# A mixer and mixture-of-experts kernel: gain rows landed once and copied by ScalarE, and another order of SyncE's step

### Which function is being tuned?

```python
mod = (_silu(L0_c) @ L0_wmod).reshape(16, 6, 1, -1)
sa, ca, ga, sb, cb, gb = (mod[:, i] for i in range(6))
ga = (2 * (ga >= 0) - 1) * jnp.maximum(jnp.abs(ga), 0.25)
gb = (2 * (gb >= 0) - 1) * jnp.maximum(jnp.abs(gb), 0.25)
h = _layernorm(x) * (1 + ca) + sa            # x: 16 x 512 x 256
x = x + ga * attn(h)                         # projections, causal convolutions of 4 taps, gated scan, output projection
h = _layernorm(x) * (1 + cb) + sb
x = x + gb * ffn(h)
# ffn: rn = layernorm(h) * gamma + beta; probs = softmax(rn @ gate.T); top 2 of 8 experts;
#      out = sum over both of probs * (gelu(h @ w1[e].T) @ w2[e].T),  w1: 8 x 512 x 256, w2: 8 x 256 x 512
```

### Which lines change?

The `gb` row of a sequence is loaded into a buffer of its own, `mod_gb`, of 256 words in each partition. ScalarE copies it into the four row groups of the sequence's buffer (`gains`), behind the copies of `w_stage` in its step; for the last sequence, behind the first tanh of the next step. GpSimd's scatter waits for that copy (`gain_ok`) and no longer for the load. SyncE's step goes: next x; store of x and load of `gb` for c; `ga` row; `cs` rows; expert weights. The load of `gb` waits for the copy of the sequence before, and no longer for a scatter. The buffers `h2` move up by 256 words.

```diff
--- before.py
+++ after.py
@@ -40,7 +40,7 @@
 EXPERT_WORDS = 8320
 STAGE = (M * E * F + FC * E * C) // B
 HW = TAPS + T
-SPARE_AT = 12064
+SPARE_AT = 12320
 ARENA = 16000
 S = 64.0
 S2 = S * S
@@ -400,6 +400,7 @@
         mixer_end = at[0]
         mod_ga = place(at, [C])
         mod_cs = place(at, [2, C])
+        mod_gb = place(at, [C])
         h2_tsb = place(at, [M, T])
         w_stage = place(at, [STAGE])
         dead_end = at[0]
@@ -457,7 +458,7 @@
         assert at[0] <= dead_end
         table_dve, table_ok, padding_ok, padded = map(sem, ("table_dve", "table_ok", "padding_ok", "padded"))
         zeroed, free_ok = sem("zeroed"), sem("free_ok")
-        last_gain = sem("last_gain")
+        gain_ok = count("gain_ok", 1)
         last_scaled, last_shifted = sem("last_scaled"), sem("last_shifted")
 
         dve_settled, pool_settled = sem("dve_settled"), sem("pool_settled")
@@ -536,46 +537,32 @@
                         sp.dma_start(X[:, bass.ds((t + 3) * J, J), :],
                                      x[bass.ds((t + 3) * T, T), :].rearrange("(j p) c -> p j c", p=P)
                                      ).then_inc(x_in.sem, 16)
+
+                    if has(c):
+                        x1_ok.wait(sp, c)
+                        sp.dma_start(out[bass.ds(c * T, T), :].rearrange("(j p) c -> p j c", p=P),
+                                     X[:, bass.ds(c * J, J), :]).then_inc(stored, 16)
+                        gain_ok.wait(sp, c - 1)
+                        gain_in.wait(sp, c - 1)
+                        sp.dma_start(mod_gb, mod_rows[bass.ds(c, 1), 3 * C:4 * C].to_broadcast([P, C])
+                                     ).then_inc(gain_in.sem, 16)
                     if has(a):
-
-                        stage_lo.wait(sp, b)
-                        stage_in.wait(sp, b)
-                        sp.dma_start(w_stage, w12[bass.ds(a * P, P), :]).then_inc(stage_in.sem, 16)
                         attn_ok.wait(sp, b)
                         ga_in.wait(sp, b)
                         sp.dma_start(mod_ga, mod_rows[bass.ds(a, 1), 0:C].to_broadcast([P, C])
                                      ).then_inc(ga_in.sem, 16)
-
-                    def scale_rows():
+                    if has(b):
 
                         h2_ok.wait(sp, b - 1)
                         cs_in.wait(sp, b - 1)
                         sp.dma_start(mod_cs.rearrange("p q c -> p (q c)"),
                                      mod_rows[bass.ds(b, 1), C:3 * C].to_broadcast([P, 2 * C])
                                      ).then_inc(cs_in.sem, 16)
-
-                    def gain_rows(rows, k, signal):
-
-                        sp.dma_start(rows[:, :, GAIN:ROW],
-                                     mod_rows[bass.ds(k, 1), 3 * C:4 * C].unsqueeze(1).to_broadcast([P, J, C])
-                                     ).then_inc(signal, 16)
-
-                    if has(b):
-                        scale_rows()
-                    if has(c):
-                        x1_ok.wait(sp, c)
-                        sp.dma_start(out[bass.ds(c * T, T), :].rearrange("(j p) c -> p j c", p=P),
-                                     X[:, bass.ds(c * J, J), :]).then_inc(stored, 16)
-                        if not final(c):
-                            wait_scattered(sp, c - 2, 1 - s)
-                            gain_in.wait(sp, c - 1)
-                            if isinstance(c, int) and c == 1:
-                                sp.wait_ge(spare_out, 16 * 6)
-                            gain_rows(h2[1 - s], c, gain_in.sem)
-                    if final(b):
-                        u_lo.wait(sp, b)
-                        ssq_ok.wait(sp, b)
-                        gain_rows(h2_last, b, last_gain)
+                    if has(a):
+
+                        stage_lo.wait(sp, b)
+                        stage_in.wait(sp, b)
+                        sp.dma_start(w_stage, w12[bass.ds(a * P, P), :]).then_inc(stage_in.sem, 16)
 
                 sp.dma_start(X[:, J:2 * J, :], x[T:2 * T, :].rearrange("(j p) c -> p j c", p=P)
                              ).then_inc(x_in.sem, 16)
@@ -651,10 +638,7 @@
                         slot_ok.wait(pool, d)
                         tagged.wait(pool, d)
                         prob_ok.wait(pool, d)
-                        if final(d):
-                            pool.wait_ge(last_gain, 16)
-                        else:
-                            gain_in.wait(pool, d)
+                        gain_ok.wait(pool, d)
                         settle()
                         scatter(buffer, pieces)
 
@@ -729,6 +713,12 @@
                         nc.scalar.activation(rows[:, j, 0:C], flat(X[:, bass.ds(k * J + j, 1), :]), ACT.Identity,
                                              scale=r2[:, j:j + 1], bias=off2[:, j:j + 1]).then_inc(normed2.sem, 1)
 
+                    def gains():
+
+                        gain_in.wait(act, c)
+                        nc.scalar.activation(rows_of(c, 1 - s)[:, :, GAIN:ROW], mod_gb.unsqueeze(1).to_broadcast([P, J, C]),
+                                             ACT.Copy).then_inc(gain_ok.sem, 1)
+
                     def silu_g(m):
                         projected.wait(act, b, 2 * M + m + 1)
                         u_lo.wait(act, b - 1)
@@ -760,6 +750,8 @@
                     if has(d):
                         spread_ok.wait(act, d)
                         nc.scalar.activation(flat(spread), flat(spread), ACT.Tanh, scale=0.5).then_inc(tanh_s.sem, 1)
+                    if final(c):
+                        gains()
                     if has(b):
                         for m in range(M):
                             silu_g(m)
@@ -790,6 +782,8 @@
                         nc.scalar.activation(WEH[:, bass.ds(b * STAGE, STAGE)], w_stage, ACT.Copy,
                                              scale=S).then_inc(stage_scaled.sem, 1)
                         nc.scalar.activation(w_stage, w_stage, ACT.Copy, scale=S).then_inc(stage_scaled.sem, 1)
+                    if has(c) and not final(c):
+                        gains()
                     if has(a):
                         tanh(0)
                         silu(0)
```

### What did one profiled run look like?

One profiled execution on the slowest core, in us unless ns is written; L12 is line 12 of the kernel. 1 busy time (PEld: TensorE's weight loads), 2 busy tenths in 40 slices (PEclk: granted clock), 3 DMA queues, 4 the chain that ended last, 5 costly groups with the idle time before them and its releaser, 6 DMA issues. The chain is left out here.

```text
span 1009.7 us, 24352 instructions
## 1 busy us (share of the span) xinstructions
PE 845.1 (84%) x6272; PEld 631.4 (63%) x6273; DVE 727.7 (72%) x2252; ACT 406.1 (40%) x721; POOL 530.4 (53%) x418
## 2 busy tenths in 40 slices
PE   4699969779797887979754059999999999999995
PEld 3355545445455454535434048998899999999984
DVE  4669968778788787878667436767677777777674
ACT  3266645455555555556332022332233333332321
POOL 1034555765567655666444605655565555555555
PEclk9799989889999899989875579999999999999998
DMA  4511356444544345534455646777777777777675
GB/s 147 155 30 53 119 151 161 141 117 151 161 156 143 119 151 161 148 131 119 120 141 189 251 156 130 141 141 136 140 145 134 150 132 146 136 146 133 133 136 68
DMA packets 108462, 139.22 MB, mean 138 GB/s; under 512 B 10240, under 2 KB 93440, under 8 KB 108432
## 3 DMA queue, kind: packets, MB, share of 16 engines
q1 hardware_dynamic: 57344, 65.41, 25.2%
q0 software_dynamic: 30688, 52.45, 24.5%
q10 hardware_dynamic: 20400, 21.02, 6.9%
HBM read 72.15 MB, written 66.69 MB: 138 GB/s over the span
## 5 line engine op out<-in xcount | busy, mean ns | idle before, releaser
L1349 POOL DMA_INDIRECT out_x<-arena x142 | 227.9, 1605 | 199.9 <-DMA out_x<-arena 82.1
L646 POOL DMA_INDIRECT sorted_x<-arena x128 | 130.1, 1016 | 113.5 <-DMA arena<-mod_rows 65.7
L1491 PE MATMUL bank<-WEH,arena 128*128 x568 | 154.9, 273 | 0.7 <-DVE arena L1433 0.7
L1475 PE MATMUL bank<-arena,WEH 128*128 128x256 f16 x568 | 155.2, 273 | 0.0
L1476 PE MATMUL bank<-arena,WEH 128*128 128x256 f16 x568 | 155.3, 273 | 0.0
L1477 PE MATMUL bank<-arena,WEL 128*128 128x256 f16 x568 | 155.2, 273 | 0.0
L1493 PE MATMUL bank<-WEH,arena 128*128 x568 | 154.8, 273 | 0.0
L1492 PE MATMUL bank<-WEL,arena 128*128 x568 | 154.8, 273 | 0.0
L1389 ACT ACTIVATE arena<-bank 128x512 f32<-128x512 f32 x142 | 82.8, 597 | 116.8 <-PE bank L1477 93.6
L1379 ACT ACTIVATE arena<-bank 128x512 f16<-128x512 f32 x71 | 42.4, 597 | 187.0 <-PE bank L1462 187.0
L1179 PE MATMUL bank<-arena,WFH 128*128 128x512 f16 x256 | 102.6, 401 | 0.0
(11 more groups left out here) (202 smaller groups left out, 1908.6 us busy)
## 6 DMA issues: line engine op xcount, KB each, us to landing
arena<-sorted_x ACTq DMA_DIRECT2D x71, 260.0 KB
arena<-sorted_x SPq DMA_DIRECT2D x71, 256.0 KB
X<-in_x SPq DMA_DIRECT2D x16, 512.0 KB, 11.7
arena<-in_w SPq DMA_DIRECT2D x16, 512.0 KB, 3.9
out_x<-X SPq DMA_DIRECT2D x16, 512.0 KB, 6.9
arena<-mod_rows SPq DMA_DIRECT2D x16, 512.0 KB, 11.9
arena<-mod_rows SPq DMA_DIRECT2D x16, 256.0 KB, 5.2
sorted_x<-arena SPq DMA_DIRECT2D x5, 516.0 KB, 7.1
```

Source lines behind the costliest of these rows:

```text
L646: pool.indirect_dma_start(sorted_x, bass.IndirectOffsetOnAxis(ap=slots_b[s][:, i:i + 1], axis=0), buffer[:, i % J], None).then_inc(scatter ...
L1349: pool.indirect_dma_start(out, bass.IndirectOffsetOnAxis(ap=index[s][:, t:t + 1], axis=0), yo[s][:, t], None, compute_op=ALU.add).then_inc ...
L1475: nc.tensor.matmul(dst, WEH[:, cols], xh[s][:, m], start=m == 0, stop=False)
L1491: nc.tensor.matmul(dst, gh[r][:, f, tok], WEH[:, cols], start=f == 0, stop=False)
```

### What were the times without the change?

| what | before |
|---|---|
| time, median of 3 runs | 1012.14 us (1006.86 to 1016.0) |
| the profiled execution: its own time, its span | 1012.4 us, 1009.7 us |
| granted TensorE clock, mean of the span | 0.917 |
| busy TensorE, VectorE, GpSimd, ScalarE | 845.1, 727.7, 530.4, 406.1 us |
| 16 loads of `gb` rows (512 KB each), median from issue to landing | 11.9 us |
| 16 loads of `cs` rows (256 KB each) | 5.2 us |
| 16 loads of expert weights (512 KB each) | 3.9 us |

### Faster or slower?

Change in run time: -4.7%.

| what | before | after |
|---|---|---|
| time, median | 1012.73 us (4 runs) | 964.49 us (963.21 to 967.5, 4 runs) |
| ratio to before, 95% interval | | 0.9534 [0.9484, 0.9585] |
| span of the profiled execution | 1009.7 us | 961.5 us |
| granted TensorE clock, mean of the span | 0.917 | 0.935 |

The kernel became 48 us faster; 966 us were forecast. The span lost 48.2 us.

What follows compares the result with a forecast made beforehand. Steps of the first half were held by GpSimd's exposed wait for gain rows, with VectorE's work as the floor afterwards. 3.3 us less over 14 steps gives 46 us: 1012 - 46 = 966 us, range 946 to 988 us.

Steps and rivals of the forecast that it cites:

- The main cause: Mixer and routing: gain rows, issued only after SyncE's wait for the low weights, leave GpSimd idle 6.2 and 6.4 us.
- The exposed wait and its followers: Behind GpSimd's late shift of h2, TensorE waits 4.0 us and VectorE 2.7 us; a step loses 2.7 to 4.0 us.
- Over 14 steps: 46 us: First half, mixer and routing: 3.3 us less a step over 14 steps gives 46 us; experts untouched.
- In a quarter of the bytes: Gains' load: the row is issued a whole step ahead and in a quarter of the bytes, removing GpSimd's wait.
- The copy on ScalarE: One added 128x1024 copy, as large as one taking 1.05 us; mostly hidden, ScalarE being busy 28 of 55 us.
- The floor of a step: Mixer and routing: by VectorE's work a step can hardly fall under 26 to 27 us.
- the prediction's middle value: Mixer and routing: a step loses 3.3 us, the middle of 2.7 (VectorE's wait) to 4.0 us (TensorE's).
- The strongest way to the other side: Scatter's landing takes up GpSimd's gain, copy delays the tanh in 16 steps: 1029 us; chance of slower 0.03.

### Why was the prediction right?

**The main cause.** Before, SyncE issued the load of a sequence's gains at the very end of its step, behind the wait for the low weights, the low half of a part of the expert weights, which GpSimd makes near the end of its own step (L707). One step of the kernel before; L559 is the load of the gains, L613 the last instruction ahead of the scatter that needs them:

```profile
256.16 2.14 POOL L707 TENSOR_TENSOR WEL<-arena,WEH 128x1024 f32 x1
...
258.68 0.34 SPq L543 DMA_DIRECT2D arena<-in_w  x1
...
261.45 0.39 SPq L559 DMA_DIRECT2D arena<-mod_rows  x1
...
266.50 1.05 POOL L613 TENSOR_TENSOR arena<-arena,minus_half 128x4 f32<-128x4 f32 x1
```

The load lands 11.9 us after its issue (median), so more than half of its landing was exposed: GpSimd stood idle 65.7 us in 9 recorded waits of the 12 full steps, 7.3 us each, 5.5 us a step, and all that follows in its program (the shift of h2, which is an addition to the normalised rows, and the residual sum) came late for TensorE and VectorE. With SyncE's sequence alone changed, and the loads as large as before, the kernel took 963.45 us beside 964.58 us for the whole change and 1012.87 us for the kernel before on the same chip. With the gains' loads left out and SyncE's sequence that of before, a step took 28.6 us, against 32.1 before and 28.8 after. So the sequence is what made the gain, by taking the landing off GpSimd's path.

**The exposed wait and its followers** were read rightly: TensorE idle 4.0 us a step and VectorE 2.7 us behind the late shift of h2, so 2.7 to 4.0 us less a step, 3.3 in the middle. Measured: 3.4 us (32.1 to 28.8 us, mean of 12 steps). That it came so close is in part luck: the 4.0 and 2.7 us are means of the recorded waits; spread over the 12 full steps they are 3.6 and 2.2 us a step (43.5 and 25.8 us), and TensorE kept 0.9 us a step of its own (10.6 us). What brought the sum to 3.4 us is a term that the prediction did not have, TensorE's faster products. The 12 steps before and after (us, then busy TensorE, weight loads, VectorE, ScalarE, GpSimd, granted clock, DMA share, GB/s):

```profile
133.20:518.80 385.60, 317.52 (x1881) 190.59 (x1879) 306.33 (x1022) 201.86 (x364) 229.67 (x190) 0.90 0.48 141
...
132.20:477.20 345.00, 305.84 (x1877) 187.63 (x1875) 305.23 (x1022) 211.05 (x376) 230.49 (x190) 0.94 0.43 144
```

TensorE's idle time fell by 28.9 us, 2.4 us a step; its busy time fell by 11.7 us, 1.0 us a step, for nearly the same number of recorded products at a mean granted clock of 0.94 in place of 0.90.

**"Over 14 steps: 46 us"** came out as 48.2 us of span by other terms. Twelve full steps gave 40.6 us, and the start 1.0 us. The passage from the last full step to the experts gave 10.2 us, which the prediction didn't price by itself: there a normalisation waits for a scatter to land, and the time from the scatter's last issue to the normalisation fell from 9.3 to 4.2 us; and an idle time of GpSimd ahead of a scatter fell from 8.25 to 2.41 us. The passage, 73.5 us before and 63.3 after, took 62.6 and 62.0 us in the two traces with SyncE's sequence alone changed and, in the sequence of before, 65.0 us with the gains' loads left out and 65.9 us with them made smaller; so it hangs on that load, but what exactly had held up either place isn't shown. The expert half, whose program isn't touched, took 3.6 us longer (420.9 us against 417.3 us); in the six other traces with the change or a part of it, it took 418 to 424 us. Only one execution of the kernel before was traced, so whether the change has a part in this stays open.

**"In a quarter of the bytes"** was named as a reason beside the earlier issue. It isn't needed: with 512 KB a load, landing in 8.6 us, no scatter waited for the gains either. With the smaller load and the copy, but SyncE's sequence of before, the kernel took 988.71 us against 1017.42 us of before on that chip, about half of the gain: the landing stayed exposed and was only shorter, GpSimd still waiting 2.8 us a step for the copy behind it. That run also held ScalarE's normalisation behind the load, so it isn't the price of the bytes alone.

**The copy on ScalarE** was said to hide mostly; no cost of it can be measured. Made twice, it left the step at 28.8 us, and the kernel took 964.9 us.

**The floor of a step**, put at 26 to 27 us by VectorE's work, is reached in about every other step only, and there a little undercut (25.5 us). The windows of four neighbouring steps of the kernel after (us, then busy TensorE, weight loads, VectorE, ScalarE, GpSimd, granted clock, DMA share, GB/s):

```profile
220.60:246.10 25.50, 23.97 (x161) 15.02 (x159) 24.38 (x86) 17.84 (x32) 19.64 (x16) 1.00 0.40 134
246.10:277.70 31.60, 27.79 (x161) 16.95 (x160) 26.71 (x86) 18.11 (x32) 19.30 (x17) 0.89 0.45 153
277.70:304.00 26.30, 24.00 (x161) 14.97 (x159) 24.56 (x86) 17.69 (x32) 19.47 (x17) 1.00 0.43 140
304.00:335.90 31.90, 27.66 (x159) 16.89 (x158) 26.71 (x86) 18.10 (x32) 19.33 (x17) 0.89 0.44 146
```

In the short ones VectorE is busy 24.4 of 25.5 us, 96%. In the long ones its busy time is 2.2 us longer, which is one small sum that takes 2.34 us in place of 0.17 beside GpSimd's shift of h2 (last section). TensorE is busy 3.7 us longer at a lower mean clock, and both wait longer for the chain that begins with the scatter's landing: ScalarE's normalisation waits 7.4 and 7.7 us for it in the two long steps, 4.4 and 5.4 us in the short ones. The mean of the two kinds is what the prediction's middle value met; that there are two kinds it did not see.

**The strongest way to the other side**, that the landing of the scatters takes up what GpSimd gains and the copy stands on the path (1029 us), did not come: the normalisation's wait for that landing stayed as long, 6.4 us a step (77.3 us in the 12 full steps before, 77.1 us after), so the scatters land earlier by as much as the step shrinks.

### What carries over to other kernels?

A load that is issued last in a queue's step and needed early in the next one can expose most of its landing, as it did here, 7.3 of 11.9 us in 9 of 12 steps. Look for an in-order engine that waits on the same load in every step, and ask what the issuing engine was waiting for when it could have issued it; moving the issue ahead of that wait costs no buffer and no byte. Price the gain by the idle time of the engines that follow, spread over all steps (2.2 and 3.6 us here, where a step lost 3.4 us), and not by the wait itself, 5.5 us a step. A mean of recorded waits is not a mean of steps.

### What did the runs show of the hardware?

**The granted clock after a half-idle stretch.** The windows of 4 us of one long step of the kernel after, in the columns above:

```profile
250.00:254.00 4.00, 4.00 (x20) 1.80 (x19) 1.46 (x3) 2.82 (x6) 1.08 (x1) 1.00 0.44 125
254.00:258.00 4.00, 2.45 (x16) 1.39 (x15) 3.76 (x4) 3.97 (x6) 3.31 (x2) 1.00 0.00 0
258.00:262.00 4.00, 2.19 (x12) 0.85 (x10) 4.00 (x12) 2.08 (x4) 3.31 (x3) 1.00 0.44 132
262.00:266.00 4.00, 3.85 (x19) 3.04 (x20) 3.86 (x13) 2.66 (x6) 1.58 (x2) 0.63 0.18 66
266.00:270.00 4.00, 4.00 (x15) 2.61 (x14) 3.19 (x27) 2.47 (x7) 3.20 (x4) 0.51 0.32 123
270.00:274.00 4.00, 3.70 (x18) 1.47 (x16) 3.63 (x5) 2.76 (x6) 3.51 (x4) 1.00 0.33 112
```

TensorE was busy 2.45 and 2.19 of 4 us in the two windows from 254 to 262 us, and then the granted clock fell, to 0.63 in the mean of the next window and 0.51 in the one behind it, which is the lower of its two levels (1.2 of 2.4 GHz); from 270 us it was 1.00 again. So a wait of TensorE cost twice here, as idle time and as slower products behind it: over the 12 full steps the change took 28.9 us off its idle time and 11.7 us off its busy time.

**A VectorE sum held beside a GpSimd sum.** VectorE's sum of 128x6 elements takes 0.17 us, but 2.34 us when it starts just after GpSimd's sum of 128x1024. VectorE's two instances, in neighbouring steps of the kernel after:

```profile
254.71 2.34 DVE L962 TENSOR_TENSOR arena<-arena,edge 128x6 f32<-128x6 f32 x1 [0.20 <-ACT arena L777]
...
284.31 0.17 DVE L962 TENSOR_TENSOR arena<-arena,edge 128x6 f32<-128x6 f32 x1
```

GpSimd's L672 ran from 254.69 for 2.34 us beside the first, both ending within 0.02 us, and started at 284.38, after the second had begun. Both inputs of L962 lie in SBUF. VectorE's next operation, which reads one input from PSUM (L968, five in 3.37 us), kept its 3.37 us of before while GpSimd's L679 ran beside it. Before, 1 of the 16 sums took so long; after, 6 do, among them the one of each long step: GpSimd's shift of h2, no longer late behind the scatter, now starts together with it. The Trainium skill, "GPSIMD Engine Reference", section "Specifications", says that GpSimd's SBUF interfaces are shared with VectorE and that it contends with VectorE's instructions that have two SBUF inputs; the trace agrees, by the 2.34 us for a sum of 0.17 us.
